# Reordering the prologue of a fused adaLN attention and FFN kernel: late bulk loads, the first rotation and split on VectorE, the third batch's rotation behind the first maxima

## The diff under test

In SyncE's program the last chunk of X (eight batches, 1 MB) and the FFN weights are loaded after iteration 0, and chunk 3 after the first stack. The rotation and split of batch 0 are done by VectorE alone. The turns of batch 2 and the statistics of batch 4 come after all maxima of batch 0; TensorE projects batch 2 between the scores of batch 0. The layer norm of batch 3 is GpSimd's, before its constants, and GpSimd rotates batch 2 after it has split the maxima of batch 0. VectorE waits for the last chunk of X after iteration 0.

```diff
@@ -25,7 +25,7 @@
 STEPS = HEADS // 2
 LEAD = 4
 PROLOGUE = 3
-FIRST_X = 4
+FIRST_X = 3
 
 
 PE_AT = dict(qk=0, values=(3, 5, 7), last_values=1, turn_y=2, turn_y_back=3, v=4, turn_max=5, out=6, turn_x=7, gates=3)
@@ -255,11 +255,13 @@
             load_x(2)
             sp.dma_start(WO[:, :], wo).then_inc(wo_loaded, 16)
             sp.dma_start(PICK[:, :], pick).then_inc(pick_loaded, 16)
-            load_x(3)
-            load_x(4)
-            sp.dma_start(U0[:, :, :], k0.rearrange("(s p) n -> p s n", s=2)).then_inc(ffn_loaded, 16)
-            sp.dma_start(U1[:, :, :], k1.rearrange("(s p) n -> p s n", s=BLOCKS)).then_inc(ffn_loaded, 16)
-            sp.dma_start(U2[:, :, :], k2.rearrange("(s p) n -> p s n", s=BLOCKS)).then_inc(ffn_loaded, 16)
+
+            def load_late():
+
+                load_x(4)
+                sp.dma_start(U0[:, :, :], k0.rearrange("(s p) n -> p s n", s=2)).then_inc(ffn_loaded, 16)
+                sp.dma_start(U1[:, :, :], k1.rearrange("(s p) n -> p s n", s=BLOCKS)).then_inc(ffn_loaded, 16)
+                sp.dma_start(U2[:, :, :], k2.rearrange("(s p) n -> p s n", s=BLOCKS)).then_inc(ffn_loaded, 16)
 
             def slot_rows(b, slot):
 
@@ -314,11 +316,14 @@
                 if prep.exists():
                     whole_stack(prep)
 
-            for n in range(PROLOGUE):
-                whole_stack(Batch(0, n))
+            whole_stack(Batch(0, 0))
+            load_x(3)
+            whole_stack(Batch(0, 1))
             max_rows(Batch(0, 0))
+            whole_stack(Batch(0, 2))
             sp.wait_ge(norow_set, 1)
             iteration(Batch(0, 0))
+            load_late()
             with sp.Fori(0, 2) as turn:
                 for j in range(RING):
                     iteration(Batch(turn, 1 + j))
@@ -461,18 +466,13 @@
             pool.memset(NZERO[:, :, :, :], 0.0).then_inc(npart_set, 1)
             deviation(Batch(0, 1))
             deviation(Batch(0, 2))
-            pool.wait_ge(turned_k, 1)
-            first_part(Batch(0, 0))
-            pool.wait_ge(sum_ready, 1)
-            pool.wait_ge(part1, 1)
-            second_part(Batch(0, 0))
-            deviation(Batch(0, 3))
             rotate_and_split(Batch(0, 1))
-            rotate_and_split(Batch(0, 2))
-            split_max(Batch(0, 0))
+            normalise(Batch(0, 3))
             for r in range(RING):
                 constants(r)
             pool.memset(NOROW[:, :], 0.0).then_inc(norow_set, 1)
+            split_max(Batch(0, 0))
+            rotate_and_split(Batch(0, 2))
             iteration(Batch(0, 0))
             pool.wait_ge(wo_loaded, 16)
             pool.wait_ge(ga_loaded, 16)
@@ -645,9 +645,9 @@
             copy_v(Batch(0, 0))
             modulate(Batch(0, 1))
             share_of_stack(4, part2)
+            share_of_stack(5, part3)
             copy_v(Batch(0, 1))
             copy_modulation()
-            share_of_stack(5, part3)
             modulate(Batch(0, 2))
             row_ones(2)
             copy_v(Batch(0, 2))
@@ -911,24 +911,20 @@
                     for kb in range(BLOCKS):
                         low(g + 1, 0, kb)
 
-            def sum_parts(b):
-
-                wait(dve, turned_k, b.count(1, 1))
-                wait(dve, part2, b.count(1, 0))
-                dve.tensor_tensor(QK[:, :, :], TURNED[:, :, 0:SEQ], TURNED[:, :, SEQ:2 * SEQ],
-                                  ALU.add).then_inc(sum_ready, 1)
-
-            def rest_part(b):
-                wait(dve, sum_ready, b.count(1, 1))
-                wait(dve, part1, b.count(1, 1))
-                wait(dve, part3, b.count(1, 0))
-                dve.tensor_tensor(REST[:, :, :], QK[:, :, :], QKP[b.pair][:, :, 0, :], ALU.subtract).then_inc(rest_ready, 1)
-
-            def third_part(b):
-                wait(dve, rest_ready, b.count(1, 1))
-                wait(dve, part2, b.count(1, 1))
-                dve.tensor_tensor(QKP[b.pair][:, :, 2, :], REST[:, :, :], QKP[b.pair][:, :, 1, :],
-                                  ALU.subtract).then_inc(part3, 1)
+            def rotate_and_split_first(b):
+
+                halves = TURNED[:, :, 0:SEQ], TURNED[:, :, SEQ:2 * SEQ]
+                parts = QKP[b.pair]
+                dve.wait_ge(turned_k, 1)
+                dve.tensor_tensor(parts[:, :, 0, :], *halves, ALU.add).then_inc(part1, 1)
+                dve.tensor_tensor(QK[:, :, :], *halves, ALU.add).then_inc(sum_ready, 1)
+                dve.wait_ge(part1, 1)
+                dve.wait_ge(sum_ready, 1)
+                dve.tensor_tensor(parts[:, :, 1, :], QK[:, :, :], parts[:, :, 0, :], ALU.subtract).then_inc(part2, 1)
+                dve.tensor_tensor(REST[:, :, :], QK[:, :, :], parts[:, :, 0, :], ALU.subtract).then_inc(rest_ready, 1)
+                dve.wait_ge(rest_ready, 1)
+                dve.wait_ge(part2, 1)
+                dve.tensor_tensor(parts[:, :, 2, :], REST[:, :, :], parts[:, :, 1, :], ALU.subtract).then_inc(part3, 1)
 
             def measure(b):
                 statistics(b)
@@ -952,28 +948,23 @@
             turn_q(first)
             measure(third)
             turn_k(first)
-            sum_parts(first)
+            rotate_and_split_first(first)
+            turn_q(second)
+            turn_k(second)
+            normalise(third)
             measure(fourth)
-            normalise(third)
-            rest_part(first)
-            third_part(first)
             dve.wait_ge(eye_loaded, 16)
             dve.tensor_copy(EYEB[:, :], EYE[:, :]).then_inc(eyeb_set, 1)
-            turn_q(second)
-            turn_k(second)
-            normalise(fourth)
             for j in range(STEPS):
                 maxima(first, j)
-                if j == 1:
-                    turn_q(third)
-                    turn_k(third)
-                if j == 4 and DVE_AT["statistics"] > 1:
-                    measure(Batch(0, 4))
+            turn_q(third)
+            turn_k(third)
+            measure(Batch(0, 4))
             for j in range(LEAD):
                 maxima(second, j)
-            for n in range(5):
-                dve.wait_ge(x_loaded[n], 16)
+            dve.wait_ge(x_loaded[3], 16)
             iteration(Batch(0, 0))
+            dve.wait_ge(x_loaded[4], 16)
             with dve.Fori(0, 2) as turn:
                 for j in range(RING):
                     iteration(Batch(turn, 1 + j))
@@ -1251,22 +1242,24 @@
                 f_layer2(g)
 
 
-            for n in range(PROLOGUE):
-                b = Batch(0, n)
-                turn_x(b)
-                if n == 0:
-                    pe.wait_ge(mod_loaded, 32)
-                    pe.wait_ge(silu_step, 3)
-                    modulation((0, 1))
-                    pe.wait_ge(wqk_loaded, 32)
-                project(b, "q", WQ, q_ready, turned_q, n)
-                project(b, "k", WK, k_ready, turned_k, n)
-                if n == 0:
+            first, second, third, fourth = (Batch(0, n) for n in range(4))
+            turn_x(first)
+            pe.wait_ge(mod_loaded, 32)
+            pe.wait_ge(silu_step, 3)
+            modulation((0, 1))
+            pe.wait_ge(wqk_loaded, 32)
+            for b in (first, second):
+                if b.known == 1:
+                    turn_x(second)
+                project(b, "q", WQ, q_ready, turned_q, b.known)
+                project(b, "k", WK, k_ready, turned_k, b.known)
+                if b.known == 0:
                     pe.wait_ge(wv_loaded, 16)
                 project_v(b)
-                if n == 1:
-                    pe.wait_ge(gates_loaded, 32)
-                    modulation((2, 3, 4, 5))
+            pe.wait_ge(gates_loaded, 32)
+            modulation((2, 3, 4, 5))
+            turn_x(third)
+
             def first_pass(n, pairs):
 
                 for j in pairs:
@@ -1276,8 +1269,13 @@
             first_pass(0, range(0, 1))
             pe.wait_ge(mod_copied, 1)
             first_pass(0, range(1, 3))
-            turn_x(Batch(0, PROLOGUE))
-            first_pass(0, range(3, STEPS))
+            project(third, "q", WQ, q_ready, turned_q, 2)
+            first_pass(0, range(3, 4))
+            project(third, "k", WK, k_ready, turned_k, 2)
+            first_pass(0, range(4, 5))
+            project_v(third)
+            first_pass(0, range(5, STEPS))
+            turn_x(fourth)
             first_pass(1, range(0, 2))
             turn_max(Batch(0, 0))
             first_pass(1, range(2, LEAD))
```

## The computation

```python
# x: (16, 256, 128) f32; 16 heads of 8; c: (16, 128); wmod: (128, 768); k0, k1, k2 boolean
mod = (silu(c) @ wmod).reshape(16, 6, 1, 128)
sa, ca, ga, sb, cb, gb = (mod[:, i] for i in range(6))
ga = sign(ga) * maximum(abs(ga), 0.25)          # the same for gb
h = layernorm(x) * (1 + ca) + sa
q, k, v = h @ w_q.T, h @ w_k.T, h @ w_v.T       # each (16, 256, 16 heads, 8)
q, k = rope(q), rope(k)
att = softmax(q @ k.T / sqrt(8))                # per batch and head, 256 x 256
x = x + ga * ((att @ v) @ w_o.T)
h = layernorm(x) * (1 + cb) + sb
# ffn: concat(h, -h) -> 512 -> 512 -> 128 with weights +1/-1 from k0, k1, k2, relu * 2 between
x = x + gb * ffn(h)
```

## Baseline

| | us |
|---|---|
| median of 3 runs | 364.96 (364.74 to 366.24) |
| the profiled execution | 365.49, its span 363.7 |
| busy: TensorE / VectorE / ScalarE / GpSimd | 324.4 / 276.5 / 231.8 / 174.6 |

### Its profile

How to read it: one execution, slowest core, us unless ns; L and a number is a source line. 1 busy time by engine, 2 the same in 40 slices (tenths; PEclk the granted TensorE clock), 3 DMA queues, 4 the chain that set the end, 5 groups by cost and what they waited for, 6 DMA issues and landing times.

```text
span 363.7 us, 8804 instructions
## 1 busy us (share of the span) xinstructions
PE 324.4 (89%) x2937; PEld 201.2 (55%) x2937; DVE 276.5 (76%) x473; ACT 231.8 (64%) x454; POOL 174.6 (48%) x277
## 2 busy tenths in 40 slices
PE   2955799999999999999999899788999999999995
PEld 2731345555455455455555454343588888888883
DVE  3879879888898898898889789972746776677452
ACT  3260567777787787887887787777635554555442
POOL 4678474865864955955955734523030331133100
PEclk9995689999999999999999999999999999999999
DMA  7953153424424415315325223000000000000000
GB/s 197 286 131 89 29 164 93 110 48 108 105 49 112 98 39 123 91 39 132 79 53 132 67 66 96 7 2 10 0 3 29 0 29 29 29 0 29 30 31 29
DMA packets 39677, 25.38 MB, mean 70 GB/s; under 512 B 4048, under 2 KB 39264, under 8 KB 39520
## 3 DMA queue, kind: packets, MB, share of 16 engines
q1 hardware_dynamic: 39200, 24.73, 26.4%
q10 hardware_dynamic: 448, 0.27, 0.3%
HBM read 5.06 MB, written 2.11 MB: 20 GB/s over the span
## 4 chain that ended last, share of the span: by engine, by line
PE 77%; ACT 8%; DVE 7%; issue 4%; DMA 2%; ACTq 1%; POOL 0%; SPq 0%; DVEq 0%; POOLq 0%
PE OT L1109 17%; PE S L1079 9%; PE S L1219 8%; PE S L1220 8%; PE P L1123 4%; PE P L1042 4%; DVE NMAX L771 4%; PE S L1067 3%; PE S L1035 3%; PE P L1139 3%; ACT OTS L548 3%; PE P L1054 2%; ACT HT L516 2%; PE S L1209 2%; PE P L1228 2%
## 5 line engine op out<-in xcount | busy, mean ns | idle before, releaser
L771 DVE TENSOR_REDUCE NMAX<-S 128x4 f32<-128x1024 f32 x128 | 153.9, 1218 | 24.5 <-PE S L1067 23.2
L543 ACT ACTIVATE PT<-S 128x512 f32<-128x512 f32 x256 | 139.2, 599 | 27.9 <-PE S L1079 27.8
L1079 PE MATMUL S<-ST 64*128 64x256 bf16 x512 | 81.8, 275 | 7.6 <-ACT PT L543 4.7
L1067 PE MATMUL S<-ST 64*128 64x256 bf16 x512 | 80.4, 283 | 7.6 <-DVE NMAX L771 7.6
L1109 PE MATMUL OT<-PT,VS 128*32 128x256 f32 x1024 | 69.4, 389 | 0.0
L884 DVE SCALAR_TENSOR_TENSOR LO<-S,HI 128x512 fp32r<-128x512 f32 x64 | 41.6, 686 | 32.5 <-ACT HI L601 31.8
L1079 PEld LDWEIGHTS S<-ST 64*128 64x128 bf16 x512 | 34.5, 95 | 43.3 <-ACT PT L543 28.6
L601 ACT ACTIVATE HI<-S 128x512 fp32r<-128x512 f32 x60 | 32.9, 604 | 35.6 <-PE S L1220 35.6
L1219 PE MATMUL S<-HI,W 128*128 128x512 f32 x128 | 51.5, 402 | 0.0
L1220 PE MATMUL S<-LO,W 128*128 128x512 f32 x128 | 50.4, 394 | 0.0
L453 POOL TENSOR_TENSOR FHLO<-FH,FHHI 128x512 fp32r<-128x512 f32 x8 | 10.3, 1289 | 66.7 <-DVE FHHI L866 66.7
(11 more groups left out here) (122 smaller groups left out, 465.1 us busy)
## 6 DMA issues: line engine op xcount, KB each, us to landing
ST<-QKP SPq DMA_DIRECT2D x94, 128.0 KB, 2.5
SWAPPED<-TURNED SPq DMA_DIRECT2D x52, 64.0 KB, 2.0
out<-OUT SPq DMA_DIRECT2D x8, 256.0 KB, 2.1
X<-in_x SPq DMA_DIRECT2D x1, 1024.0 KB, 7.7
ST<-MROW SPq DMA_DIRECT2D x16, 64.0 KB, 2.0
GA<-gate_rows SPq DMA_DIRECT2D x1, 1024.0 KB, 4.8
ST<-NOROW SPq DMA_DIRECT2D x12, 64.0 KB, 2.1
ROPE<-in_rope SPq DMA_DIRECT2D x1, 512.0 KB, 3.5
```

The costliest lines, as they stand in the source:

```text
L543: act.activation(PT[:, h % (2 * QUAD), :, :], S2[h % 2][:, :, :], ACT.Exp).then_inc(exp_ready, 1)
L771: dve.tensor_reduce(NMAX[:, b.pair, :, :, j].rearrange("p t a -> p a t"), S1[j % 2][:, :, :, :], AX.X, ALU.max, negate=True).then_inc(max_ ...
L1067: ins = pe.matmul(S1[j % 2][:, a, t, :], rows[:, 0, t * LANES:(t + 1) * LANES], rows[:, 1, :], start=True, stop=True)
L1079: ins = pe.matmul(S2[h % 2][:, t, :], rows[:, 1, t * LANES:(t + 1) * LANES], rows[:, 0, :], start=True, stop=True)
```

## On the chip

The edit cost 2.4% of the run time.

The changed kernel is slower: 372.86 us (median of 5 runs, 371.91 to 374.87) against 364.8 us, ratio 1.0235, 95% interval 1.0198 to 1.0271. Timed again beside the kernel before, the ratio was 1.0237 (1.0181 to 1.0294). The profiled execution took 374.87 us, the longest of the five, and its span is 373.1 us.

The account below looks back on a forecast made before the run. Before the loop a chain of waits between VectorE, GpSimd and the stack transfers was taken to bound the kernel, from batch 1 on TensorE. Sum: 365.0 - 2 + 6 + 0.5 = 369.5 us, range 366 to 372.5.

Parts of the forecast that it names:

- VectorE stops at the new wait: After iteration 0: last X chunk lands near 62.0 us on the old clock, so VectorE stands still for 7.5 us.
- The stop costs TensorE about 6 us: After iteration 0: TensorE runs on for two maxima, stops at the third and loses about 6 us, not made up later.
- The prologue gains 2 us: Before the loop: first maximum at about 21.2 instead of 22.94 us, batch 0's iteration gains 1.5 to 3 us; summed as 2.
- A lower clock after the pause may add 0.5 us: In the loop after the pause: a lower granted clock may add 0.5 us.
- VectorE's slack doesn't make up for it: Loop: TensorE, at 9 tenths, can't recover; counter-case: slack mostly absorbs the pause, 3 us gained, 362.5 us (faster by over 0.5%: 0.07).

## Review

### Why the direction was right and the size too small

The main cause of the outcome is the late load. The last 1 MB of X is issued only after iteration 0, behind the stack of batch 3, and VectorE waits for it at once: 10.17 us of idle time on VectorE and 7.73 us on TensorE, in a stretch in which TensorE had been at 9 tenths. With nothing but the late loads and their wait put into the old kernel, it took 374.0 us against 363.27 us (ratio 1.028, 1.023 to 1.0331), no less than the whole change. With all else of the change and the loads at the start, it took 365.38 us against the same 363.27 us (1.0065). So of the 2.35% the late loads account for about 1.7 points by that difference, and put in alone they cost 2.8; the two parts don't simply add up.

The prediction said slower, 369.5 us, from 366 to 372.5 us; 372.86 us were measured. Its steps:

- *VectorE stops at the new wait because the chunk is issued behind the stack of batch 3, and TensorE stops two maxima later.* Right, and seen in both traces of the changed kernel. I put the landing near 62.0 us on the old clock; with the 2 us that I gave the prologue that makes 60.0 us, and VectorE went on at 62.33 and 62.22 us. That 62.0 is so near is luck, as two errors offset each other: the issue came at 55.76 us, 1.3 us before the 57.1 us of the old trace and not 2 us before it, and the load took 6.34 us, not 4.8 us.
- *The stop costs TensorE about 6 us.* Too little. It stood still for 7.73 us in one trace and 6.69 us in the other. The term was mis-sized in the load's length, 1.5 us of it. The 4.8 us came from a load of another kind, which copies 8 KB to all partitions. The old kernel's own load of 1 MB of X, issued at the start among other loads, had taken longer than either (DMA issues of before, 0 to 80 us):

```profile
X<-in_x SPq DMA_DIRECT2D x1, 1024.0 KB, 7.7
```

- *The prologue gains 2 us.* This is the step that failed most. Timed, it was a loss of 2.1 us: with the loads at the start the kernel took 365.38 us against 363.27 us. The first maximum did begin 2.06 us earlier (20.88 us against 22.94 us). But TensorE's projections of batch 2 then stood between the scores of batch 0 at a low clock (2.07 us for four matmuls, granted clock 0.61), and VectorE waited 1.03 and 1.32 us for them; the two turns and the statistics, moved behind the first eight maxima, still had to be done. When batch 0's second pass began, the lead was 1.06 us (37.10 us against 38.16 us), under the 1.5 us at least that I forecast, and at the projections of that iteration 0.34 us (38.79 us against 39.13 us). With the loads early, VectorE came to the first maximum of iteration 1 at 53.08 us; the kernel before came to it at 54.56 us in one trace and at 52.93 us in another. So the 1.5 us that one pair of traces shows is within what the old kernel's own traces differ by; most of it is a stretch at the lower clock in the old kernel's first trace (granted clock 0.68 from 45 to 50 us, 1.00 in its second trace and with the loads early). So the traces show where the early lead went. Where the timed 2.1 us (0.65%, from 0.33% to 0.97%) are lost isn't settled, as the trace with the loads early and the second one of before end 0.4 us apart.
- *A lower clock after the pause may add 0.5 us.* Right in kind, too small. The 0.5 us came from no row. The clock was at 1.2 GHz from 60 to 65 us and for most of the next 5 us. With 18 matmuls put in front of the standstill it stayed at 1.00, and from the restart to the next iteration the kernel gained 2.1 us on the changed one. The 2.1 us rest on two traces. The whole time didn't fall by it (372.57 us, ratio 1.0256), and why isn't shown; the added work took 8.01 us, and TensorE came to the restart 0.56 us later.
- *VectorE's slack doesn't make up for it.* Right. In the second traces of both kernels the changed one was 9.3 us behind in iteration 1 and the profiled executions ended 10.2 us apart (374.71 us and 364.50 us; the medians beside each other are 8.7 us apart).

Together, against the forecast of 4.5 us net: the load 1.5 us longer, its issue 0.7 us less advanced than the 2 us taken off, and the clock 1.6 us dearer make 8.3 us, near the 8.06 us measured. This is an estimate from single traces, and with the second trace of before, whose stack issue ended at 55.72 us, the issue gained nothing and the same sum makes 9.6 us.

With the wait moved to the iteration that first reads the chunk, and the load left where it was, the kernel took 366.43 us against 363.27 us (1.0082), so most of the loss is the wait's. What is left isn't clear of the 1.0065 with the loads early. In the one trace of that kernel, its slowest execution (370.0 us), the pause was gone, but the swap transfers of batch 4 stood behind the bulk loads, GpSimd waited 5.26 us for them, and TensorE 2.81 us for the stack that followed. The Trainium skill, page "DMA: Bandwidth & Descriptors", section "Queues, rings and completion order", says that each DMA engine consumes the descriptors of one issuer's ring in order; all these transfers are SyncE's, and the trace agrees, with 3.5 to 4.7 us to land instead of 2.0.

### What to carry to other kernels

A bulk load moved behind latency-bound transfers has to be followed to its first waiter: add up the issue time of what stands before it and its own landing time, taken from a load of the same kind, and compare that with when the next engine waits, and with which small transfers now come behind it. A gain made earlier counts only as far as it reaches the issue of that load: the first maximum was 2.06 us earlier here, the issue 1.3 us earlier than in one trace of the old kernel, and no earlier than in the other, whose stack issue ended at 55.72 us. An earlier first step of a chain is only a gain if its later steps keep up; look at what was put between them, at the clock that stretch is granted, and at how far two traces of the same kernel differ there.

### What the runs showed of the hardware

- The moment at which TensorE's early matmuls turn short differs from run to run of the same code. The four matmuls of batch 1's q projection took 2.07 us in one trace of the kernel before and 1.13 us in the other, though the granted clock in the rows of 10 to 15 us is 1.00 in both. The Trainium skill, page "TensorE: Matmul & The Clock Gate", section "Part 1: The HAM clock gate", calls the count of slow matmuls at a kernel's start run-variable; the two traces agree. The first maxima of the two traces began only 0.27 us apart (22.94 us and 22.67 us), as batch 2's k projection was a slow one in the second (1.89 us against 1.03 us).
- A later stretch at the lower clock differed too. From 45 to 50 us the granted clock was 0.68 in one trace of the kernel before and 1.00 in the other, and the start of iteration 1 lay 1.63 us apart (54.56 us and 52.93 us), in a kernel whose gain was forecast at 2 us.
- A transfer of 1 MB that copies 8 KB to all partitions took 4.8 us; 1 MB of X took 6.34 us with the FFN weights issued behind it and six stack transfers ahead of it, and 7.7 us among the loads at the start of the kernel before. No run separates the kind of load from the traffic around it.
- A standstill of 7.73 us was followed by some 5 us of work at the lower clock: the rows give 0.64 as the mean of 65 to 70 us, which is 3.6 us of it at 0.50, and TensorE went on at 63.61 us.
